# The last route's products scattered to token order, and read back in plain loads

## What was changed

In the last route ScalarE no longer stores the product tile. GpSimd scatters its rows by an indirect DMA to `y_d`, at row 1 + 2 * token + k (k is the first or second expert of the token); places that hold nothing go to spare rows behind. The route's table now holds these slots, and the token ids are worked out from them. Once all scatters have landed, SyncE reads `y_d` back in four loads of 1 MB, each with both product rows of four token tiles; the last sums are taken in place, chunk by chunk, and stored in four stores.

```diff
-        return turn * 16 + 16
+        return turn * 16 + self.credits
...
+        y_d = dram("y_d", [1 + SLOTS + DOWN[1].nt * P, D])
...
+            for b in range(2):
+                sp.wait_ge(phase[DOWN[1]].y_stored[b].sem, phase[DOWN[1]].y_stored[b].landed(DOWN[1].nt // 2 - 1))
+            tiles = H // CHUNKS
+            for c in range(CHUNKS):
+                rows = y_d[1 + c * 2 * P * tiles:1 + (c + 1) * 2 * P * tiles, :]
+                sp.dma_start(last_in[c].rearrange("p t k d -> p t (k d)"),
+                             rows.rearrange("(t p k) d -> p t (k d)", p=P, k=2)).then_inc(chunk_loaded[c].sem, 16)
+            out_v = out.rearrange("(t p) d -> p t d", p=P)
+            for c in range(CHUNKS):
+                t = H + c * tiles
+                sp.wait_ge(o_ready.sem, o_ready.after(H + c))
+                sp.dma_start(out_v[:, t:t + tiles, :], last_in[c][:, :, 0, :]).then_inc(last_stored.sem, 16)
...
+            def scatter_rows(r, i, b):
+                n = phase[r]
+                pool.wait_ge(n.y0_ready.sem, n.y0_ready.after(i))
+                pool.tensor_copy(idx_y[b][:, :], slots[:, ds(i, 1)]).then_inc(slot_idx.sem, 1)
+                pool.wait_ge(slot_idx.sem, slot_idx.after(i))
+                alone(pool)
+                pool.indirect_dma_start(y_d[:, :], indexed(idx_y[b], 0), y_s[b][:, 0:D], None)\
+                    .then_inc(n.y_stored[b].sem, 16)
+
             def gather_sorted(r, beside=None):
                 def body(it, tiles):
                     for j in range(BODY):
                         if j < tiles:
                             gather_rows(r, it * BODY + (j + AHEAD), (j + AHEAD) % 4)
                         if j in GATHERS and beside is not None and tiles == BODY:
                             beside(it, GATHERS.index(j))
+                        if r is DOWN[1] and j > 0:
+                            scatter_rows(r, it * BODY + (j - 1), (j - 1) % 2)
+                    if r is DOWN[1]:
+                        scatter_rows(r, it * BODY + (BODY - 1), (BODY - 1) % 2)
...
-            products_stored(DOWN[1])
-            with pool.Fori(0, H // 4) as it:
-                for b in range(4):
-                    gather_outputs(DOWN[1], it * 4 + (H + b), b)
...
                 y = y_s[j % 2][:, 0:D] if r.matrix == "down" else y_s[j % 2]
+                if r is DOWN[1]:
+                    return
                 act.dma_start(sorted_d[r][ds(i * P, P), :], y).then_inc(n.y_stored[j % 2].sem, 16)
...
-            with act.Fori(0, H // 4) as it:
-                for b in range(4):
-                    output(it * 4 + (H + b), b, it + H // 4)
+            for c in range(CHUNKS):
+                act.wait_ge(chunk_loaded[c].sem, chunk_loaded[c].landed(1))
+                for k in range(H // CHUNKS):
+                    t = c * (H // CHUNKS) + k
+                    y0 = last_in[c][:, k, 0, :]
+                    act.activation(y0, y0, ACT.Copy, scale=comb["down"][:, 0, H + t:H + t + 1]).then_inc(o_y0.sem, 1)
...
+            def close_slots(r, at):
+                def then(ins):
+                    ins.then_inc(dve_step.sem, 1)
+                    dve.wait_ge(dve_step.sem, step.next())
+                then(dve.tensor_tensor(slot_f[:, :], id_f[:, 0:r.nt], bank[at][:, r.nt:2 * r.nt], ALU.add))
+                dve.tensor_scalar(slots[:, :], slot_f[:, :], -1.0, 0.0, ALU.add, ALU.max)
+                then(dve.tensor_scalar(is_spare[:, :], slot_f[:, :], 0.0, None, ALU.is_equal))
+                then(dve.tensor_tensor(is_spare[:, :], is_spare[:, :], spare[:, :], ALU.mult))
+                then(dve.tensor_scalar(ids[r][:, :], slots[:, :], 1, None, ALU.logical_shift_right))
+                dve.tensor_tensor(slots[:, :], slot_f[:, :], is_spare[:, :], ALU.add).then_inc(routed.sem, 1)
...
-            with dve.Fori(0, H // 4) as it:
-                for b in range(4):
-                    output_part(it * 4 + (H + b), b, it + H // 4)
+            for c in range(CHUNKS):
+                tiles = H // CHUNKS
+                for k in range(tiles):
+                    t = c * tiles + k
+                    dve.wait_ge(o_y0.sem, o_y0.after(H + t))
+                    y0, y1 = last_in[c][:, k, 0, :], last_in[c][:, k, 1, :]
+                    dve.scalar_tensor_tensor(out=y0, in0=y1, scalar=comb["down"][:, 1, H + t:H + t + 1], in1=y0,
+                                             op0=ALU.mult, op1=ALU.add).then_inc(o_sum.sem, 1)
+                dve.wait_ge(o_sum.sem, o_sum.after(H + (c + 1) * tiles - 1))
+                y0 = last_in[c][:, :, 0, :]
+                dve.tensor_tensor(y0, y0, x_sb[:, H + c * tiles:H + (c + 1) * tiles, :], ALU.add)\
+                    .then_inc(o_ready.sem, 1)
```

More of the change, by code:

```diff
@@ L80 @@
 GROUPS = (Group(0, GATE), Group(1, *UP), Group(2, DOWN[0]), Group(3, DOWN[1]))
+CHUNKS = 4
 BODY = 8
@@ L147, in block_kernel @@
         inter_d = [dram(f"inter_d{h}", [H * P, INNER]) for h in range(2)]
-        sorted_d = {r: dram(f"sorted{r.n}", [r.nt * P, D if r.matrix == "down" else INNER]) for r in ROUTES}
+        sorted_d = {r: dram(f"sorted{r.n}", [r.nt * P, D if r.matrix == "down" else INNER]) for r in ROUTES
+                    if r is not DOWN[1]}
+        SLOTS = 2 * H * P
+        y_d = dram("y_d", [1 + SLOTS + DOWN[1].nt * P, D])
         bank = [ctx.enter_context(nc.psum_tensor(f"bank{i}", [P, 512], F32)) for i in range(8)]
@@ L164, in block_kernel @@
         start_h = sb("start_h", [P, T, 2], BF16)
+        slot_i, slot_part = sb("slot_i", [P, 2], I32), sb("slot_part", [P, 2])
+        slot_start = sb("slot_start", [P, H, 2], BF16)
+        spare_i, spare = sb("spare_i", [P, DOWN[1].nt], I32), sb("spare", [P, DOWN[1].nt])
+        slot_f, is_spare = sb("slot_f", [P, DOWN[1].nt]), sb("is_spare", [P, DOWN[1].nt])
+        slots = sb("slots", [P, DOWN[1].nt], I32)
+        idx_y = [sb(f"idx_y{b}", [P, 1], I32) for b in range(2)]
         mean, rstd, rstd12 = (sb(n, [P, T]) for n in ("mean", "rstd", "rstd12"))
@@ L276, in block_kernel @@
         out_s = [inter[b // 2][:, b % 2 * D:(b % 2 + 1) * D] for b in range(4)]
+        last_in = [in8[:, c * 2 * INNER:(c + 1) * 2 * INNER].rearrange("p (t k d) -> p t k d", k=2, d=D)
+                   for c in range(CHUNKS)]
         dve_step, pool_step = sig("vector_step"), sig("pool_step")
-        x_loaded = [sig(f"x_loaded{c}") for c in range(4)]
+        chunk_loaded = [sig(f"chunk_loaded{c}") for c in range(4)]
         consts_loaded, consts_made = sig("consts_loaded"), sig("consts_made")
@@ L321, in __init__ @@
                 self.y0_ready = sig(f"y0_ready{r.n}", 2)
-                self.y_stored = [sig(f"y_stored{r.n}_{b}", 16) for b in range(2)]
+                self.y_stored = [sig(f"y_stored{r.n}_{b}", 0 if r is DOWN[1] else 16) for b in range(2)]
         phase = {r: Phase(r) for r in ROUTES}
@@ L334, in block_kernel @@
         o_stored = [sig(f"o_stored{b}", 16) for b in range(4)]
+        slot_idx = sig("slot_idx")
+        last_stored = sig("last_stored")
         def give(eng, *signals):
             for s in signals:
-                eng.sem_inc(s.sem, s.credits)
+                if s.credits:
+                    eng.sem_inc(s.sem, s.credits)
         waited = {}
@@ L364, in _ @@
                 sp.dma_start(x_sb[:, c * 8:(c + 1) * 8, :], x_v[:, c * 8:(c + 1) * 8, :])\
-                    .then_inc(x_loaded[c].sem, 16)
+                    .then_inc(chunk_loaded[c].sem, 16)
             def flat(a):
@@ L429, in _ @@
                     load_as_freed(2, w_down, UP[1])
-            with sp.Fori(0, T // 4) as it:
+            with sp.Fori(0, H // 4) as it:
                 for b in range(4):
@@ L434, in _ @@
                     sp.dma_start(out[ds(t * P, P), :], out_s[b]).then_inc(o_stored[b].sem, 16)
+            for b in range(2):
[10 more added lines that the diff above has]
+                sp.dma_start(out_v[:, t:t + tiles, :], last_in[c][:, :, 0, :]).then_inc(last_stored.sem, 16)
             for b in range(4):
-                sp.wait_ge(o_stored[b].sem, o_stored[b].landed(T // 4 - 1))
+                sp.wait_ge(o_stored[b].sem, o_stored[b].landed(H // 4 - 1))
+            sp.wait_ge(last_stored.sem, last_stored.landed(CHUNKS - 1))
             for b in range(2):
@@ L461, in _ @@
             pool.wait_ge(pool_step.sem, step.next())
+            pool.iota(slot_i[:, :], pattern=[[1, 2]], base=1, channel_multiplier=2).then_inc(pool_step.sem, 1)
+            pool.wait_ge(pool_step.sem, step.next())
+            pool.iota(spare_i[:, :], pattern=[[P, DOWN[1].nt]], base=1 + SLOTS,
+                      channel_multiplier=1).then_inc(pool_step.sem, 1)
+            pool.wait_ge(pool_step.sem, step.next())
             pool.affine_select(out=ident[:, :], in_=ident[:, :], compare_op=ALU.not_equal, fill=1.0,
@@ L474, in _ @@
             pool.tensor_copy(start_h[:, :, :], start_i[:, :, :]).then_inc(pool_step.sem, 1)
+            pool.wait_ge(pool_step.sem, step.next())
```

(40 more changed lines are left out.)

## What the kernel has to compute

```python
def _moe_linear(x, router_w, expert_w):
    logits = x @ router_w.T
    vals, idx = jax.lax.top_k(logits, K)                 # K = 2 of E = 8 experts
    probs = jax.nn.softmax(vals, axis=-1)
    onehot = jax.nn.one_hot(idx, n_exp, dtype=x.dtype)
    combine = jnp.einsum('tk,tke->te', probs, onehot)
    out = jnp.zeros((x.shape[0], expert_w.shape[1]), x.dtype)
    for e in range(n_exp):
        out = out + combine[:, e:e + 1] * (x @ expert_w[e].T)
    return out
g = _moe_linear(xt, router_gate, w_gate)                 # 256 -> 1024
u = _moe_linear(xt, router_up, w_up)                     # 256 -> 1024
inter = jax.nn.silu(g) * u
d = _moe_linear(inter, router_down, w_down)              # 1024 -> 256
x = x + d
```

## Where the time went without the edit

| | us |
|---|---|
| median of 3 executions | 1551.28 (1549.2 to 1556.0) |
| the profiled execution's own span | 1549.6 |
| first row gather of the last route begins | 1302.1 |
| last matmul of the last route ends | 1483.6 |
| last add of the outputs begins | 1543.2 |
| busy over the span: PE / VectorE / ScalarE / GpSimd | 1349.7 / 605.5 / 504.1 / 554.6 |

### Profiler output for the unedited kernel

The page is one execution under the profiler, slowest core; times in us unless marked ns, Lnnn a source line. Parts: engine busy times, 40 slices in busy tenths (PEclk is TensorE's granted clock), DMA queues, the critical chain, the costliest instruction groups (busy, mean ns, idle before and its releaser), DMA issues.

```text
span 1549.6 us, 23319 instructions
## 1 busy us (share of the span) xinstructions
PE 1349.7 (87%) x5716; PEld 878.3 (57%) x5717; DVE 605.5 (39%) x1521; ACT 504.1 (33%) x840; POOL 554.6 (36%) x794
## 2 busy tenths in 40 slices
PE   3899899993599999999996999996999998999920
PEld 1444457882344444444443555554988997888820
DVE  4443436777733311111112554552444552222212
ACT  2444421111022222222223565543455542222211
POOL 2000003220233333323333666623565632555245
PEclk9999999995599999999998999997999998999965
DMA  5211253326166455654555999979999963766423
GB/s 166 109 81 81 104 213 145 149 80 222 56 207 223 179 204 211 227 195 176 180 183 207 336 346 360 365 264 359 329 332 323 342 236 105 206 193 199 156 78 98
DMA packets 103543, 318.57 MB, mean 206 GB/s; under 512 B 15425, under 2 KB 38849, under 8 KB 96321
## 3 DMA queue, kind: packets, MB, share of 16 engines
q0 software_dynamic: 40320, 137.39, 27.6%
q10 hardware_dynamic: 41728, 96.59, 16.2%
q1 hardware_dynamic: 21440, 83.89, 14.8%
HBM read 185.70 MB, written 132.12 MB: 205 GB/s over the span
## 4 chain that ended last, share of the span: by engine, by line
PE 76%; issue 7%; POOL 5%; DVE 5%; ACT 3%; DMA 3%; ACTq 1%; DVEq 0%; POOLq 0%
PE bank L1005 46%; PE bank L981 6%; PE bank L902 4%; PE bank L842 3%; PE bank L836 3%; PE bank L1048 3%; PE bank L862 2%; PE bank L891 2%; PE bank L888 2%; POOL arena L525 2%; PE bank L1041 2%; POOL arena L536 1%; DMA arena<-sorted,idx 1%; PE bank L817 1%; PE bank L830 1%
## 5 line engine op out<-in xcount | busy, mean ns | idle before, releaser
L1005 PE MATMUL bank<-arena 128*128 x2496 | 855.5, 489 | 5.0 <-ACT arena L701 4.1
L1005 PEld LDWEIGHTS bank<-arena 128*128 128x128 f32 x2496 | 460.9, 193 | 253.1 <-issue 223.4
L1477 DVE COPY arena<-bank 128x512 f32<-128x512 f32 x144 | 99.5, 691 | 363.4 <-PE bank L1005 363.3
L712 ACT ACTIVATE arena<-bank 128x512 f32<-128x512 f32 (+1 forms) x232 | 121.0, 521 | 365.4 <-PE bank L1005 362.8
L514 POOL DMA_INDIRECT arena<-x_d,idx_s x152 | 160.1, 1054 | 130.2 <-POOL idx_s L511 124.7
L701 ACT ACTIVATE arena<-bank 128x256 f32<-128x256 f32 (+1 forms) x232 | 106.2, 458 | 295.0 <-PE bank L981 144.8
L981 PEld LDWEIGHTS bank<-ident,arena 128*128 128x128 f32 x944 | 119.3, 147 | 97.6 <-issue 86.1
L511 POOL COPY idx_s<-ids 128x1 int32 (+1 forms) x232 | 56.2, 242 | 330.2 <-PE bank L981 226.1
L981 PE MATMUL bank<-ident,arena 128*128 128x128 f32 x944 | 147.0, 280 | 25.9 <-issue 12.2
L525 POOL DMA_INDIRECT arena<-sorted,idx x128 | 121.7, 951 | 57.9 <-issue 32.2
L514 POOL DMA_INDIRECT arena<-inter_d,idx_s x80 | 81.7, 1021 | 66.5 <-POOL idx_s L511 65.7
(11 more groups left out here) (188 smaller groups left out, 1196.9 us busy)
## 6 DMA issues: line engine op xcount, KB each, us to landing
sorted<-arena ACTq DMA_DIRECT2D x152, 512.0 KB, 2.7
inter_d<-arena SPq DMA_DIRECT2D x32, 512.0 KB, 5.3
sorted<-arena ACTq DMA_DIRECT2D x80, 128.0 KB, 3.3
gate_d<-arena SPq DMA_DIRECT2D x8, 1024.0 KB, 3.9
v_d<-arena SPq DMA_DIRECT2D x8, 1024.0 KB, 3.9
arena<-gate_d SPq DMA_DIRECT2D x8, 1024.0 KB, 5.1
arena<-v_d SPq DMA_DIRECT2D x8, 1024.0 KB, 6.9
arena<-in_w_gate SPq DMA_DIRECT2D x8, 1024.0 KB, 4.5
```

The source lines that it names most:

```text
L712: ins = act.activation(y_s[j % 2][:, 0:w], bank[4 + 2 * (j % 2)][:, 0:w], ACT.Copy)
L1005: ins = pe.matmul(bank[4 + 2 * (j % 2) + h][:, 0:w], rows_t[j % 2][:, k * P:(k + 1) * P], w_sb[:, ds(e * SLAB + (k * width + h * w), w)], ...
L1477: dve.tensor_copy(y_s[j % 2][:, 512:1024], bank[5 + 2 * (j % 2)][:, :]).then_inc(n.half_ready.sem, 1)
```

## Forecast, written ahead of the run

GpSimd was to pace the last route's bodies: 45 us lost there, 7 returned by the last eight tiles, about 1.5 added, some 39 in all; less 36 from the tail, about 3 slower: 1554 us, 1542 to 1571 8 times in 10.

## Measured

About level: a run takes 0.48% more time than it did.

| | before | after |
|---|---|---|
| median of 11 executions, us | 1551.28 (1548.07 to 1556.34) | 1560.12 (1557.2 to 1562.86) |
| span of the profiled execution, us | 1549.6 | 1556.5 |
| GpSimd's first row gather of the last route (index copy), us | 1301.1 | 1303.1 |
| end of the route's last matmul, us | 1483.6 | 1531.1 |
| from there to the end of the span, us | 66.0 | 25.4 |

The ratio of after to before is 1.0048, with a 95% interval of 1.0033 to 1.0063: slower, by about half a per cent. The spans split it into three parts: the last route begins 2.0 us later, takes 45.5 us longer (228.0 in place of 182.5), and the tail behind it is 40.6 us shorter. 2.0 + 45.5 - 40.6 = 6.9 us, the difference of the spans. These parts are read from one execution of each kernel.

The account below looks back on a forecast made before the run.

Parts of the forecast that it names:

- The main mechanism: Last route: a scatter per tile makes GpSimd the pace, PE ends some 39 us later; the tail returns 36.
- Both terms of the sum: Whole kernel: PE ends the last route some 39 us later, and the tail behind it is 36 us shorter.
- that GpSimd never waits in these tiles: Four bodies of the last route: GpSimd has no slack, so its work alone gives 45.8 us a body.
- Price of a scatter: Last route, every tile: index copy and indirect DMA cost GpSimd 1.99 us, like a row gather.
- Length of a body: Eight tiles of the last route: 45.8 us of GpSimd where PE paced 34.6; four bodies lose 45 us.
- The last eight tiles: End of the last route, no output gathers: PE has its rows early, follows GpSimd, about 27 us for 34.6.
- Start of the route: Ahead of the last route: the longer closing of the slot table adds about 1.5 us.
- The tail: From the last product copy to the end of the span: 29 to 30 us for 66.0, 36 less.
- The last term: End of the tail: the last store and the close take 5.9 us, as in the kernel before.
- The net: Whole kernel: 39 us lost in the route less 36 gained in the tail, about 3 us slower.

Follow-up runs that it names:

- the kernel with both edits: Slot indices copied together with the row gather's, and ScalarE's output scaling put behind its product copy, against the changed kernel: 1535.80 us, ratio 0.9875 to the kernel before.

## Looking back

### Why the prediction was nearly right

The time was forecast at 1554 us and measured at 1560.12 (before: 1551.28; ratio 1.0048, 95% interval 1.0033 to 1.0063). The main mechanism held: a scatter per tile on GpSimd makes GpSimd the pace of the first 32 tiles of the last route, and the tail gives most of it back. Both terms of the sum were too small, and two steps failed: that GpSimd never waits in these tiles, and that it sets the pace of the last eight as well.

**Main cause.** GpSimd's time in the last route. An indirect scatter costs it 2.04 us per tile (index copy, a gap of 0.85 us until the DMA may read the index, 0.99 of issue). The route takes 45.5 us longer (182.5 to 228.0), and the tail behind the last matmul only 40.6 less (66.0 to 25.4). Storing the product tiles plainly from ScalarE's queue, which leaves the output rows in sorted order, gave back the whole route (182.0 us) and took 1511.66 us in one execution. Adding to that kernel only two arithmetic operations per tile on GpSimd, 2.29 us with their index copy and with no DMA, made the route 236.0 us and the time 1567.74, also in one execution. So it is GpSimd's time, not the traffic or the landing of the scatters. The Trainium skill, DMA: Bandwidth & Descriptors, in the section on SWDGE vs HWDGE vs iDMA, says that a DMA issued from GpSimd has its descriptors computed there in software, while those from ScalarE and SyncE have theirs made by hardware. By that rule making the descriptors of a scatter takes GpSimd's time as those of a gather do, and this case agrees: 0.99 us of GpSimd for each scatter of 128 rows, as for each row gather.

**Price of a scatter: right. Length of a body: the waits were left out.** A scatter was priced like a row gather, 1.99 us, and took 2.04. A pair of tiles without a wait was priced at 11.46 us of GpSimd (7.48 + 2 x 1.99) and took 11.38. Four bodies of eight tiles were priced at 45.8 us each. They took 50.6, 46.6, 46.7 and 47.4, together 8 us more than priced. The sum was taken as if GpSimd never waited, and that step failed. In the first body GpSimd waits 1.93 us for the first product to be copied out, and its second scatter begins 3.03 us after its index copy in place of 0.85. The kernel before has such a gap of 3.01 us in its first body too, so the scatters need not be its cause, and the traces do not tell it. At each body's end two scatters stand in a row, and the second waits 0.7 to 1.5 us for ScalarE, which is itself held up to 10 us by the output rows that GpSimd now gathers late. Putting ScalarE's product copy ahead of its output scaling took some 4 us off the kernel (1555.88 us; the two intervals of the ratio just overlap).

The forecast also took 34.6 us for all four bodies of the kernel before, but the first took 38.5. So the bodies cost 48.9 us more than before (191.3 for 142.4), where 45 had been forecast: 3.9 more, not 8.

**The last eight tiles: the wrong engine as the pace.** PE was to have its rows early and to follow GpSimd, in 27 us, 7 less than before. They took 30.8, 3.4 less. PE was not ahead: seven of the eight products were still to be computed, and it was busy for 30.15 of the 30.80 us, waiting for gathered rows for 0.61 us. It worked at its own 4.33 us a tile, and GpSimd waited up to 2.33 us per scatter for the product copies.

**Start of the route: near, in part by luck.** The longer closing of the slot table was put at 1.5 us. The route began 2.0 us later. From the first operation that closes the table to GpSimd's first index copy it took 0.64 us before and 1.64 after, so the closing is worth 1.0. The other 1.0 lies ahead of it and cannot be put down to the change: in the changed kernel and the five made from it all that work is the same, and their routes began between 1301.4 and 1307.0 us.

**The tail: mis-sized the other way.** It was put at 29 to 30 us and took 25.4. The scatter up to the loads took 4.05 us (4.6 expected), the four loads of 1 MB 13.9 (14.3), the last sums 3.8 (4.6) and the rest 3.6 (5.9). The last term was carried over from the old tail, and at 2.3 us it was the larger part of the miss.

**The net.** The route's side came out 47.5 us (2.0 + 48.9 - 3.4) for 39, the tail's 40.6 for 36. The misses of 8.5 and 4.6 us partly cancelled, and 6.9 us remained for 3. That the time came out within half a per cent of the forecast owes something to this luck. With two terms of 40 us that nearly cancel, an error of a tenth in either is as large as the forecast difference.

**What the wait table did not tell.** ScalarE's wait for the output rows was 132.9 us in the route, one of the two longest, on an engine that PE depends on. Halving it to 62.4 us, by letting ScalarE copy the product out first, moved the route by 2.5 us. When the GpSimd program had been shortened first, by copying the scatter's index together with the next row gather's (one gap of 0.83 us for both, 1546.12 us), the same change of order moved it by 9.8 us, to 1535.80 us in all, ratio 0.9875 [0.9833, 0.9917] to the kernel before.

### What to carry to other kernels

Before work is moved to a helper engine, add up that engine's whole cycle, the gaps between its own instructions included, and compare it with the pace: GpSimd looked half idle by its busy time (18.2 of 34.6 us in a body) and in truth had 1.2 us free in 8.7. A late gather loop is not free to turn into a scatter: each tile's cost moves from 16 output tiles in the tail to 40 product tiles in a loop that has a pace of its own. If index copies and indirect DMAs alternate on one engine, copy the indices of several DMAs together; here this alone turned half a per cent lost (ratio 1.0048) into half a per cent won (0.9954).

### What the runs showed of the hardware

- The gap from an index copy on GpSimd to the indirect DMA that reads it was mostly 0.83 to 0.85 us, whichever way the DMA went. From a copy to an arithmetic operation that waits for it, it was 0.21, and between two indirect DMAs that need no new index 0.30. So nearly half of a scatter's 2.04 us is this gap.
- The scatters of 128 rows of 1 KB landed a median of 2.4 us after issue, no later than the plain stores of such tiles in the kernel before (3.3). The traffic beside them differed (DMA share 0.48 in place of 0.68 in a body), so the two are no measure of each other, but a cost of the irregular rows in landing does not show.
- Four loads of 1 MB issued together were all in after 13.9 us, and the first after 5.7, so sums can begin long before the last has landed.
- In the kernel after, the granted clock in the stretch from 1347.8 to 1353.3 us was 0.69, that is, part of it at 1.2 GHz and part at 2.4, right behind a wait of PE of 2.3 us; the 16 matmuls there took 5.40 us, where others took 3.62. In the three bodies of the kernel with both edits the clock was 1.00 throughout, and in the bodies of the kernel after 0.91 to 0.99, yet their lengths are explained by GpSimd's time without it.
